# Moving the Newton steps of two token tiles from GpSimd to VectorE, ahead of the first weight's low part

### Which function is being tuned?

```python
def _layernorm(x, axis=-1, eps=1e-05):
    m = jnp.mean(x, axis=axis, keepdims=True)
    v = jnp.var(x, axis=axis, keepdims=True)
    return (x - m) / jnp.sqrt(v + eps)

x = x + cross_attention(_layernorm(x), ctx, wq, wk, wv, wo)   # q = einsum('bsd,ed->bse', x, wq), ...
x = x + sparse_attention(_layernorm(x), Wq, bq, Wk, bk, Wv, bv)
x = x + spline_ffn(_layernorm(x), gamma, beta, bases, slopes, scale)
```

### What does the change do?

The loop that makes roots and Newton steps on GpSimd covers tiles 0 and 1 only. For tiles 2 and 3 GpSimd makes both roots in one operation after the variance of tile 3. Their Newton steps are five operations on VectorE, two columns wide, placed after the cast of the first weight piece (L1038) and before the subtraction of its low part (L1041).

```diff
--- before.py
+++ after.py
@@ -504,8 +504,11 @@
                 pool.wait_ge(ln_ready, k + 1)
 
             pool.wait_ge(consts_ready, 2)
-            for t in range(NT):
+            for t in range(2):
                 shift(t, t)
+            pool.wait_ge(ln_var, NT)
+            nc.gpsimd.tensor_tensor(rs0[:, 2:4], var[:, 2:4], power[:], ALU.pow).then_inc(ln_pow, 2)
+            pool.wait_ge(ln_pow, NT)
 
             pool.wait_ge(piece_hi, 1)
             half = slice(P, 2 * P)
@@ -1036,6 +1039,14 @@
 
             dve.wait_ge(raw_full[0], 16)
             V.tensor_copy(slot[:, 0, 0, :], raw[:, 0, :]).then_inc(piece_hi, 1)
+            dve.wait_ge(ln_pow, NT)
+            a, b, c = (rsq[:, 2:4, m] for m in range(3))
+            chain.link(V.tensor_tensor(a, rs0[:, 2:4], var[:, 2:4], ALU.mult))
+            chain.link(V.tensor_tensor(a, a, rs0[:, 2:4], ALU.mult))
+            chain.link(V.tensor_scalar(b, a, -0.5, 1.5, ALU.mult, ALU.add))
+            chain.link(V.tensor_tensor(c, b, rs0[:, 2:4], ALU.mult))
+            V.scalar_tensor_tensor(out=a, in0=mv[:, 2:4, 0], scalar=-1.0, in1=c, op0=ALU.mult,
+                                   op1=ALU.mult).then_inc(ln_ready, 2)
             dve.wait_ge(piece_hi, 1)
             half = slice(0, P)
             V.tensor_tensor(wcols(0)[:, 1, :, half], raw_cols[:, :, half], wcols(0)[:, 0, :, half].bitcast(F32),
```

### What did one profiled run look like?

The page is one execution under the profiler, slowest core; times in us unless marked ns, Lnnn a source line. Parts: engine busy times, 40 slices in busy tenths (PEclk is TensorE's granted clock), DMA queues, the critical chain, the costliest instruction groups (busy, mean ns, idle before and its releaser), DMA issues. The chain is left out here.

```text
span 1241.2 us, 14602 instructions
## 1 busy us (share of the span) xinstructions
PE 1193.8 (96%) x5842; PEld 992.2 (80%) x5842; DVE 755.6 (61%) x1061; ACT 506.0 (41%) x723; POOL 87.6 (7%) x121
## 2 busy tenths in 40 slices
PE   6999999999999999999999999999999999999982
PEld 6888888778888888888888888878787888788871
DVE  5332358875766756747657667543446336877777
ACT  4331334453433532443434325412314224677861
POOL 3000000000000000000000000000010011522222
PEclk9999999999999999999999999999999999999995
DMA  5222032232042142231321431422322301100001
GB/s 208 102 95 76 1 106 81 86 136 102 34 170 102 40 164 69 102 118 52 138 100 35 170 103 46 158 83 87 153 102 74 131 11 58 35 2 18 18 1 35
DMA packets 16675, 105.45 MB, mean 85 GB/s; under 512 B 2480, under 2 KB 2656, under 8 KB 4832
## 3 DMA queue, kind: packets, MB, share of 16 engines
q1 hardware_dynamic: 16320, 104.50, 23.5%
q0 software_dynamic: 288, 0.02, 0.1%
HBM read 102.38 MB, written 2.11 MB: 84 GB/s over the span
## 5 line engine op out<-in xcount | busy, mean ns | idle before, releaser
L1751 PE MATMUL psum<-slot,xT 128*128 128x512 f32 x1776 | 450.4, 391 | 0.9 <-issue 0.9
L1751 PEld LDWEIGHTS psum<-slot,xT 128*128 128x128 f32 x1776 | 332.4, 188 | 69.6 <-issue 1.3
L1751 PE MATMUL psum<-xT,slot 128*128 128x512 f32 (+1 forms) x768 | 172.8, 384 | 0.6 <-POOL slot L532 0.6
L1921 PE MATMUL psum<-slot,qT 128*128 128x512 f32 x680 | 163.7, 392 | 2.3 <-DVE slot L1159 1.3
L1751 PEld LDWEIGHTS psum<-xT,slot 128*128 128x128 f32 x768 | 140.1, 188 | 29.0 <-POOL slot L532 1.0
L1921 PEld LDWEIGHTS psum<-slot,qT 128*128 128x128 f32 x680 | 126.5, 188 | 28.9 <-issue 3.3
L1921 PE MATMUL psum<-slot,qs 128*128 128x512 f32 x504 | 118.4, 389 | 0.0
L713 ACT CAST slot<-slot_raw 128x2048 fp32r<-128x2048 f32 x39 | 74.9, 1920 | 100.6 <-PE psum L1751 55.9
L1921 PEld LDWEIGHTS psum<-slot,qs 128*128 128x128 f32 x504 | 94.5, 188 | 19.6
L1751 PE MATMUL psum<-xslot,xT 128*128 128x512 f32 x240 | 93.5, 389 | 0.0
L1159 DVE TENSOR_TENSOR slot<-slot_raw,slot 128x2048 fp32r<-128x2048 f32 x39 | 89.0, 2287 | 4.8 <-ACT slot L713 3.6
(11 more groups left out here) (254 smaller groups left out, 1397.5 us busy)
## 6 DMA issues: line engine op xcount, KB each, us to landing
slot_raw<-in_keys_dram SPq DMA_DIRECT2D x25, 1024.0 KB, 4.7
slot_raw<-in_values_dram SPq DMA_DIRECT2D x17, 1024.0 KB, 4.8
xslot_raw<-in_values_dram SPq DMA_DIRECT2D x15, 1024.0 KB, 4.8
xslot_raw<-in_keys_dram SPq DMA_DIRECT2D x7, 1024.0 KB, 4.9
xres<-in_x_dram SPq DMA_DIRECT2D x8, 512.0 KB, 4.5
raw<-in_wq_dram SPq DMA_DIRECT2D x4, 1024.0 KB, 6.5
raw<-in_wk_dram SPq DMA_DIRECT2D x4, 1024.0 KB, 4.7
raw<-in_wv_dram SPq DMA_DIRECT2D x4, 1024.0 KB, 4.8
```

Of the source, the lines that this page charges most:

```text
L1751: ins = nc.tensor.matmul(dst, st(a), mov(c), start=first and n == 0, stop=last and n == 2, skip_group_check=shared)
L1921: ins = nc.tensor.matmul(psum[:, bank0 + m, :], q_part(f, a, c, m), half_rows(k_buf(g, (K_LO if b else K_HI)[f]), c), start=first and b == ...
```

### What were the times without the change?

| | us |
|---|---|
| measured time, median of 3 (range) | 1242.47 (1240.93 to 1243.05) |
| profiled execution: its time / the span of its trace | 1243.02 / 1241.2 |
| TensorE matmul busy | 1193.8 (96%) |
| VectorE, ScalarE, GpSimd busy | 755.6 (61%), 506.0 (41%), 87.6 (7%) |
| mean of a root on GpSimd, L481 | 0.556 |
| VectorE, tile 3: aggregate starts, add of eps starts | 10.75, 11.00 |
| ScalarE writes tile 2, tile 3: start, length | 14.29, 1.24; 16.28, 1.24 |
| TensorE turns tile 2, tile 3: start, length | 16.71, 1.91; 19.70, 1.03 |
| TensorE busy in 14.8 to 16.6, in 16.6 to 60 | 1.73 of 1.80; 43.40 of 43.40 |

### What was expected?

TensorE sets the end and VectorE opens its stretch: root done near 12.8 us, steps at 14.0, GpSimd's hold until 15.3, so L1041 and TensorE 3.0 us late. Likeliest sum +3.0 us: 1245.5 us, range 1243.5 to 1247.2.

### Faster or slower?

Change in run time: +0.29%.

| | before | changed |
|---|---|---|
| time, median of 8 executions (range), us | 1242.59 (1240.93 to 1243.09) | 1245.97 (1245.6 to 1246.63) |
| profiled execution: time / span, us | 1243.02 / 1241.2 | 1246.16 / 1244.3 |
| TensorE busy, us | 1193.8 | 1193.5 |
| VectorE, GpSimd busy, us | 755.6, 87.6 | 758.4, 83.9 |

The ratio is 1.0029, with a 95% interval of 1.0019 to 1.0038: slower by about 3.4 us. TensorE does the same work and waits longer. The executions of the kernel before lie in two groups, two at 1240.9 and 1241.1 us and six at 1242.5 to 1243.1, those of the changed kernel all between 1245.6 and 1246.6; the last experiment is on that.

What follows compares the result with a forecast made beforehand.

Steps and rivals of the forecast that it cites:

- VectorE's subtraction, not the norm of tiles 2 and 3, opens TensorE's stretch: TensorE's first early product, 14.87 us: waits for VectorE's low parts; tiles 2 and 3, ready at 15.53 and 17.52, not awaited.
- the earlier tile 3 buys nothing: Tile 3's normalisation: bringing it forward by a microsecond should buy nothing, as TensorE is busy until it turns it at 19.70.
- the pair root is held by the cast: GpSimd's root for tiles 2 and 3: possible at 11.15 us, just as VectorE's cast runs; ends near 12.8.
- five steps cost 1.2 us: VectorE's five dependent steps after the root: about 0.25 us each, ending at 14.0, so L1041 starts 1.7 us late.
- VectorE waits for the whole of GpSimd's subtraction: GpSimd's half of the low part (2.36 us), from near 12.9 to 15.3: VectorE waits for whole GpSimd instructions.
- VectorE's subtraction would be the one held, by 3.0 us in all: L1041, beside GpSimd's half of the low part: runs 15.3 to 16.55 us, 3.0 us late.
- this case: VectorE's small steps wait for GpSimd's half of the low part as well: L1041 nearer 3.9 us late.
- TensorE's start moves the end one for one, with nothing else: TensorE from its first early product on: start moves as much as L1041, no gap behind absorbs it; +3.0 us likeliest.
- a clock effect for a possible gain of 1.2 us: Early matmuls, slow by time since kernel began: later start gives 1.2 us back; without contention +0.5, 1243.0 us; within 0.2% 26%.

Runs made afterwards that it cites:

- the last experiment: Kernel before with extra identity turns on TensorE in all three waits ahead of the early products (48, 6, 12): 1240.93 us, ratio 0.9990.

### Why the forecast time held although one step was wrong and one incomplete

The main cause: the change puts five small operations between VectorE's cast of the first weight piece and its subtraction of the low part, and lets GpSimd's 2.34 us half of that subtraction run beside them. VectorE's subtraction started 3.56 us later, counted from the start of the cast, and TensorE, which is busy without a gap from its first early product on (the first matmul of the projection), began 3.53 us later. The kernel went from 1242.59 to 1245.97 us, and all of the loss arises in the first 25 us: behind them the traces of both kernels have 1219.7 and 1219.2 us left. Of the 3.56 us, 2.05 are the overlap: one small step took 2.21 us beside GpSimd's half, and 0.16 us when that half was made to wait for VectorE's. The subtraction then started 1.52 us late, and that kernel took 1243.62 us. The other 1.52 us are the wait for the pair root, GpSimd's one operation for the roots of tiles 2 and 3 (0.57), and the five steps in a chain (0.95).

Point by point:

- That VectorE's subtraction, not the norm of tiles 2 and 3, opens TensorE's stretch: right. Tile 2 was normalised from 15.76 us on and turned only at 20.00. With GpSimd's half made to wait for VectorE's, tile 2 was normalised from 14.11 us on, 14.29 in the kernel before, and the kernel was still slower than before by 0.17% (0.08% to 0.26%). That the earlier tile 3 buys nothing was right for the same reason. The slack is small, though: with the steps moved behind the low parts of tiles 0 and 1, TensorE started on time, then waited 2.17 us for tile 2, and the time was 1244.97 us.
- That the pair root is held by the cast: it fits, though no run took the cast away. The root took 1.52 us and ended 0.56 us after the cast; the wait on VectorE was 0.60 us. Forecast 12.8 us for its end, measured 12.61 in an execution whose cast began 0.24 us earlier.
- That five steps cost 1.2 us: near. Undisturbed, they put 0.95 us between the root and the subtraction.
- That VectorE waits for the whole of GpSimd's subtraction: right. **That VectorE's subtraction would be the one held, by 3.0 us in all: this step failed.** The second small step was held instead, 2.21 us for an operation of 0.16, and the three steps behind it (0.55 us from the third step's start to the subtraction's) came after the hold rather than inside it. The prediction had named this case and priced it at 3.9; it was 3.56. With the steps rewritten so that each reads one tensor and one column, none was held and VectorE's subtraction was (2.11 us instead of 1.22); TensorE began 2.78 us late instead of 3.53, and the time was 1245.38 us: that kernel does what the prediction described.
- What decides which of these operations is held: a VectorE step with two tensors in SBUF against a GpSimd operation that reads SBUF. The Trainium skill, SBUF — State Buffer, section "Who interferes with whom", says that a VectorE instruction with two SBUF inputs contends with a GpSimd instruction that reads SBUF, and that whoever issues first keeps the shared pair of ports for its whole instruction. The traces agree: 0.16 us for the first step, which began 0.04 us ahead of GpSimd's subtraction, 2.21 us for the second, which began behind it, and 0.21 to 0.46 us for each pair of steps with one tensor input; subtractions with one input in SBUF and one in PSUM were not held either (2.47 us for four, with GpSimd's half beside them or without it). This does not cover casts. The row from which the prediction took the hold is a VectorE cast with one input, which took 1.26 us instead of 0.42 beside a GpSimd memset of 0.95 us, so a single input is not enough to escape.
- That TensorE's start moves the end one for one, with nothing else: incomplete. The prediction held a clock effect for a possible gain of 1.2 us, from a pace set by the time since the kernel began. The pace goes with TensorE's own work. After 4.95 us without work the granted clock was 0.50 when the early products began. In the kernel before, the wait is about 1.2 us; its executions fall into two groups, 1240.9 and 1242.7 us, and with 66 extra turns of the identity matrix in TensorE's waits all ten were at 1240.7 to 1241.2, the eight first products taking 1.19 us instead of 2.05. The changed kernel has no execution that corresponds to the lower group. With 62 such turns in its waits eight of ten executions came to 1244.04 to 1244.28. The Trainium skill, TensorE: Matmul & The Clock Gate, section "What's actually happening", says that idleness puts the array's clock at half rate and sustained work restores it; by that rule the longer wait costs, and the traces agree (0.50 and 11 matmuls in 2 us after the wait, 19 later).
- The size, +3.0 us forecast and 3.4 measured, owes something to luck. Against an execution of the kernel before whose early products ran at the lower clock the change costs about 3.1 us, against one at the higher about 5. Of the eight executions of the kernel before that the result rests on, six were of the former kind, which is why a sum without the clock came within 0.5 us. In a later series of 22 half were, and the median was 1241.57 us; against that the changed kernel would be 4.4 us slower.

No profile of an unaltered execution of the kernel before in its lower group was taken; that its early products ran at the higher clock is inferred from the kernel with the waits filled. In the kernel before and in the one with GpSimd's half delayed, the granted clock reads 1.00 while the matmuls are at the slow pace (2.05 us for eight); there the pace, not the record, tells the level. Why an execution of the kernel before falls into one group or the other stays open.

### What carries over to other kernels?

Before moving small operations from one engine to another, find the instruction that opens the bottleneck engine's next stretch, and count everything that now stands ahead of it. Count too which long instruction of the engine that was relieved will now start earlier, and beside what: here the freed GpSimd began its 2.34 us subtraction 3.4 us sooner and held a two-column VectorE step for 2 us. What helped most here was to let GpSimd's long instruction wait for VectorE's (1243.62 us instead of 1245.97). Writing VectorE's small steps with one tensor input freed the steps, but the hold moved to the next VectorE operation with two, and the time hardly fell (1245.38).

### What did the runs show of the hardware?

- A VectorE operation of 128x2 with two SBUF inputs took 2.21 us beside a GpSimd subtraction of 2.34 us, and 0.16 alone; eight VectorE operations of 128x1 with one tensor input ran beside such a subtraction in 0.21 to 0.46 us a pair. Four VectorE subtractions with one input in PSUM took 2.47 us with GpSimd's subtraction beside them, and 2.47 with GpSimd idle. A GpSimd power of 128x2 took 1.52 us beside a VectorE cast of 1.22 us; one of 128x1 with no cast beside it took 0.55 to 0.58 us; one of 128x2 without a cast was not measured.
- TensorE's granted clock fell to 0.50 in waits of 4.95, 4.35 and 2.17 us (the last with the steps moved behind the low parts; the eight products ahead of that wait took 1.18 us). With 36 extra turns ahead of tile 0 in the kernel before it fell at about 12.1 us, while tile 1 was being turned, behind a wait of 2.21 us, the turn of tile 0 in 1.09 us and a wait of 0.93 us. Filling TensorE's waits ahead of its first products took the median of the kernel before from 1242.39 to 1240.93 us and left one group of executions where there had been two.
